# A graph network kernel: the group indices of both edge orders computed during the ranking stage instead of in layer 0's passes

## The diff under test

Tables by chunk, instead of by block, are built behind the counting stage: `cell_from` and `cell_steps` hold one column per chunk, 944 for order a and 944 for order b. To make room for them the conversion of the edge ids becomes a stage of its own. In five of every eight ranking chunks (`IN_TURNS`) the ranking stage makes the indices of four output chunks at once: one comparison 99x512 on VectorE, four products with three columns each on TensorE, one reduction and one sum with limit on VectorE; 490 such turns give 1,960 columns of indices for the 1,888 that are wanted. In layer 0's passes the comparison, the three products and the index sum go, with their semaphores; ScalarE copies the ready column into the fetch's index buffer where it copied it out before, and the lags between stages become shorter. The diff, cut to its core:

```diff
@@ -42,6 +42,9 @@
 
 CHX = -(-((EP + (TPC - 1) * NB * NB + (CE - TPC) * NB) // CE + 1) // 16) * 16
 GX = CHX * P
+IN_TURNS = (0, 2, 3, 5, 6, 7, 1, 4)[0:-(-CHX // 2 // (CH // DEEP))]
+IQ = CH // DEEP * len(IN_TURNS)
...
@@ -106,8 +109,9 @@
         blk_b = sbuf(top, "blk_b", [1, CHX], I32)
         dst_rel = sbuf(top, "dst_rel", [P, CHX * TPC], BF16)
         src_rel = sbuf(top, "src_rel", [P, CHX * TPC], BF16)
-        idx_ab = sbuf(top, "idx_ab", [P, CHX], I32)
-        idx_ba = sbuf(top, "idx_ba", [P, CHX], I32)
+        idx_all = sbuf(top, "idx_all", [P, QUAD * IQ], I32)
+        idx_ab = idx_all[:, 0:CHX]
+        idx_ba = idx_all[:, CHX:2 * CHX]
...
@@ -210,25 +214,57 @@
 
 
         sort = top.enter_context(ExitStack())
-        group_id = sbuf(sort, "group_id", [P, CHX])
-        last_group = sbuf(sort, "last_group", [P, 1])
-        chunk_from = sbuf(sort, "chunk_from", [P, CHX])
-        first_group = sbuf(sort, "first_group", [NB + 1, 2, NB])
-        shift_parts = sbuf(sort, "shift_parts", [NB + 1, 2, NB, 3], BF16)
         with ExitStack() as placing:
             rel2 = sbuf(placing, "rel2", [P, CH * TPC, 2], BF16)
             blk2 = sbuf(placing, "blk2", [P, 2, CH * TPC], BF16)
             iota8 = sbuf(placing, "iota8", [P, NB, TB], BF16)
             upper = sbuf(placing, "upper", [P, P])
             places = sbuf(placing, "places", [P, DEEP, TPC, NB])
+            last_group = sbuf(placing, "last_group", [P, 1])
+            cell_from = sbuf(placing, "cell_from", [NB + 1, QUAD * IQ])
+            cell_steps = sbuf(placing, "cell_steps", [NB + 1, QUAD * IQ, 3], BF16)
...
+                whole8 = sbuf(ctx, "whole8", [P, NB, TB], I16)
+                ids_in, whole_ok, part_ok = sem(ctx, "s_ids"), sem(ctx, "s_whole"), sem(ctx, "s_part")
+                with nc.Block() as block:
+                    @block.sync
+                    def _(sp):
+                        sp.dma_start(ids[:], t["edge_ids"]).then_inc(ids_in, 16)
+                        sp.wait_ge(ids_in, 16)
+                    @block.gpsimd
+                    def _(pool):
+                        pool.iota(whole8[:], [[1, NB], [0, TB]], base=0, channel_multiplier=0,
+                                  allow_small_or_imprecise_dtypes=True).then_inc(whole_ok, 1)
+                    @block.vector
+                    def _(dve):
+                        dve.wait_ge(whole_ok, 1)
+                        dve.tensor_copy(iota8[:], whole8[:])
+                        dve.wait_ge(ids_in, 16)
+                        dve.tensor_single_scalar(part[:], ids[:], P.bit_length() - 1,
+                                                 ALU.arith_shift_right).then_inc(part_ok, 1)
+                        dve.wait_ge(part_ok, 1)
+                        dve.tensor_copy(blk2[:], part[:]).then_inc(part_ok, 1)
+                        dve.wait_ge(part_ok, 2)
+                        dve.tensor_single_scalar(part[:], ids[:], P - 1, ALU.bitwise_and).then_inc(part_ok, 1)
+                        dve.wait_ge(part_ok, 3)
+                        dve.tensor_copy(rel2[:].rearrange("p e k -> p k e"), part[:])
+            clear_semaphores()
...
@@ -302,12 +335,13 @@
                                              start=True, stop=True)
                         last.then_inc(m, 1)
                         pe.wait_ge(d, 17)
-                        for s in range(2):
-                            pe.matmul(ps_b[0:NB + 1, s * P:s * P + NB], base[:, s, :], ident[0:NB, 0:NB],
-                                      start=True, stop=True)
-                            last = pe.matmul(ps_b[0:NB + 1, (2 + s) * P:(2 + s) * P + NB], steps[:, s, :],
-                                             ident[0:NB, 0:NB], start=True, stop=True)
-                        last.then_inc(m, 1)
+                        pe.wait_ge(of_ok, 5)
+                        for k, (s, a, z) in enumerate(pieces):
+                            if k:
+                                pe.wait_ge(taken, 2 * k)
+                            pe.matmul(ps_f[0:NB + 1, 0:z - a], base[:, s, :], of_block[:, s, a:z], start=True, stop=True)
+                            pe.matmul(ps_g[0:NB + 1, 0:z - a], steps[:, s, :], of_block[:, s, a:z],
+                                      start=True, stop=True).then_inc(table_ok, 1)
...
+                        dve.memset(cell_from[:], 0.0)
+                        dve.memset(cell_steps[:], 0.0)
+                        dve.tensor_scalar(is_last[:], node_id[0:NB, 0:1], float(NB - 1), FAR, ALU.is_equal,
+                                          ALU.mult).then_inc(of_ok, 1)
...
@@ -384,11 +413,30 @@
                         dve.tensor_tensor(steps[:, :, 1:], delta[:, :, 1:], delta[:, :, 0:NB],
                                           ALU.subtract).then_inc(d, 1)
                         dve.tensor_scalar(places[0:NB, DEEP - 1, TPC - 1, :], base[:, 0, 0:NB], float(TPC), None, ALU.mult)
-                        dve.wait_ge(m, 5)
-                        tables = ps_b[0:NB + 1, :].rearrange("k (w s b) -> k w s b", w=2, s=2)
-                        dve.tensor_copy(first_group[:], tables[:, 0, :, 0:NB])
-                        dve.tensor_copy(shift_T[:], tables[:, 1, :, 0:NB]).then_inc(turned_ok, 1)
-                        split(dve, shift_T[:], lambda k: shift_parts[:, :, :, k], turned_ok, 1)
+                        dve.wait_ge(of_ok, 1)
+                        dve.tensor_scalar(chunk_past[:], chunk_end[:], is_last[:], None, ALU.add).then_inc(of_ok, 1)
+                        for s in range(2):
+                            dve.tensor_scalar(of_block[:, s, :], chunk_id[0:NB, :], chunk_start[:, s:s + 1], None, ALU.is_ge)
+                        dve.wait_ge(of_ok, 2)
+                        for s in range(2):
+                            last = dve.tensor_scalar(past_it[:, s, :], chunk_id[0:NB, :], chunk_past[:, s:s + 1], None,
+                                                     ALU.is_ge)
+                        last.then_inc(of_ok, 1)
+                        dve.wait_ge(of_ok, 3)
+                        for s in range(2):
+                            dve.tensor_tensor(of_block[:, s, :], of_block[:, s, :], past_it[:, s, :],
+                                              ALU.subtract).then_inc(of_ok, 1)
+                        for k, (s, a, z) in enumerate(pieces):
+                            c, n = s * CHX + a, z - a
+                            dve.wait_ge(table_ok, k + 1)
+                            dve.tensor_tensor(cell_from[:, c:c + n], ps_f[0:NB + 1, 0:n], chunk_from[0:NB + 1, a:z],
+                                              ALU.subtract).then_inc(taken, 1)
+                            dve.tensor_copy(shift[:, 0:n], ps_g[0:NB + 1, 0:n]).then_inc(taken, 1)
+                            dve.wait_ge(taken, 2 * k + 2)
+                            dve.tensor_tensor(shift[0:1, 0:n], shift[0:1, 0:n], chunk_from[0:1, a:z],
+                                              ALU.add).then_inc(cut_ok, 1)
+                            split(dve, shift[:, 0:n], lambda i: cell_steps[:, c:c + n, i], cut_ok, 6 * k + 1)
...
@@ -408,6 +456,8 @@
                 picked = sbuf(ctx, "picked", [P, 2, TPC, NB])
                 place_of = sbuf(ctx, "place_of", [P, DEEP, TPC])
                 slot = sbuf(ctx, "slot", [P, DEEP, TPC], I32)
+                ge = sbuf(ctx, "ge_s", [NB + 1, RING, QUAD * P], BF16)
+                shifts = sbuf(ctx, "shifts_s", [P, DEEP, QUAD])
...
                 rec_chunks = t["edge_rec"].rearrange("(c p j) w -> c p (j w)", p=P, j=TPC)
+                XI = TPC * NB
+                def index_of(u, r):
+                    return u // DEEP * (QUAD * len(IN_TURNS)) + QUAD * IN_TURNS.index(r)
                 rows_a = edges_a.rearrange("g (j w) -> (g j) w", j=TPC)
...
@@ -475,6 +531,13 @@
                                 for k in range(j + 1):
                                     last = pe.matmul(ps_u[r % 2][0:NB, j * NB:(j + 1) * NB], on_dst[:, r, :, k],
                                                      on_src[:, r, :, k], start=k == 0, stop=k == j)
+                            if r in IN_TURNS:
+                                x = index_of(u, r)
+                                for i in range(QUAD):
+                                    last = pe.matmul(ps_u[r % 2][:, XI + 3 * i:XI + 3 * i + 3],
+                                                     ge[:, r % RING, i * P:(i + 1) * P],
+                                                     cell_steps[:, bass.ds(x + i, 1), :].rearrange("k o w -> k (o w)"),
+                                                     start=True, stop=True)
                             last.then_inc(U_ok, 1)
...
@@ -507,6 +570,11 @@
                         dve.sem_inc(picked_ok, 2)
 
                         def one_hots(c, u, r):
+                            if r in IN_TURNS:
+                                dve.tensor_tensor(ge[:, r % RING, :].rearrange("k (i p) -> k i p", i=QUAD),
```

(124 more changed lines are left out.)

24 lines of the change are left out of this document (1 added, 23 removed).

## The computation

```python
def _L0_gnn_ref(h, attn_w, src, dst):
    s_src = h @ attn_w[:d]
    s_dst = h @ attn_w[d:]
    e = s_src[src] + s_dst[dst]
    e = jnp.where(e >= 0, e, LEAKY_SLOPE * e)
    m = jax.ops.segment_max(e, dst, num_segments=N)
    ex = jnp.exp(e - m[dst])
    denom = jax.ops.segment_sum(ex, dst, num_segments=N)
    alpha = ex / denom[dst]
    return jax.ops.segment_sum(h[src] * alpha[:, None], dst, num_segments=N)
...
x = _layernorm(x + _L0_gnn_ref(x, L0_gnn_attn_w, src, dst), axis=-1)
x = _layernorm(x + _L1_gnn_ref(x, edge_index, edge_attr_16, ...), axis=-1)
x = _layernorm(x + _L2_gnn_ref(x, edge_index, edge_attr_2, ...), axis=-1)
x = _layernorm(x + _L3_gnn_ref(x, L3_gnn_W, L3_gnn_b, src, dst), axis=-1)
```

## Where the time went without the edit

| what | value |
|---|---|
| median of 3 runs | 22592.48 us (22586.84 to 22594.14) |
| the profiled execution: its own time, its span | 22611.42 us, 22609.0 us |
| TensorE, VectorE, ScalarE, GpSimd busy over the span | 83%, 68%, 27%, 47% |
| mean granted TensorE clock | 0.791 of full speed |
| indirect stores of the ranking stage (line 442) | 3136, 974 ns each, 3053.3 us busy; idle before them 1574.9 us, 1543.0 us of it ended by GpSimd's own issue |
| indirect fetches of the source pass (line 640) | 944, 945 ns each, 892.5 us busy; idle before them 1107.4 us |
| indirect fetches of the destination pass (line 769) | 944, 945 ns each, 892.4 us busy; idle before them 1011.4 us |

### One profiled run, no edit

The page is one execution under the profiler, slowest core; times in us unless marked ns, Lnnn a source line. Parts: engine busy times, 40 slices in busy tenths (PEclk is TensorE's granted clock), DMA queues, the critical chain, the costliest instruction groups (busy, mean ns, idle before and its releaser), DMA issues. The chain is left out here.

```text
span 22609.0 us, 673722 instructions
## 1 busy us (share of the span) xinstructions
PE 18726.0 (83%) x174034; PEld 16031.5 (71%) x174035; DVE 15296.9 (68%) x37510; ACT 6135.0 (27%) x21497; POOL 10585.4 (47%) x12591
## 2 busy tenths in 40 slices
PE   9888888878877778988889999778999997778533
PEld 9777777756667776776777777666999996555322
DVE  7666666655568888875555555665888876656665
ACT  0111111112224542223443333112333331124211
POOL 0677777744444446650013333772222237700475
PEclk9555555555559999999999999998999999955555
DMA  2011111122234454453457777333233321222223
GB/s 118 23 26 26 26 26 26 26 51 64 64 79 132 132 131 120 124 104 149 183 196 229 230 230 210 99 100 55 84 84 84 84 74 49 49 53 83 75 70 57
DMA packets 2158240, 2163.03 MB, mean 96 GB/s; under 512 B 365594, under 2 KB 1863514, under 8 KB 2150490
## 3 DMA queue, kind: packets, MB, share of 16 engines
q1 hardware_dynamic: 1634906, 1330.94, 19.2%
q0 software_dynamic: 387328, 769.26, 14.6%
q10 hardware_dynamic: 135936, 61.93, 1.0%
HBM read 1330.55 MB, written 830.18 MB: 96 GB/s over the span
## 5 line engine op out<-in xcount | busy, mean ns | idle before, releaser
L442 POOL DMA_INDIRECT edges_a<-rec_s,slot x3136 | 3053.3, 974 | 1574.9 <-issue 1543.0
L1402 POOL DMA_INDIRECT rows<-flow_src,idx x944 | 906.8, 961 | 3063.6 <-ACT idx L1412 3036.1
L494 PE MATMUL ps_l<-places,onT_s 98*128 98x98 f32 x6272 | 1929.5, 452 | 0.0
L1238 POOL DMA_INDIRECT rows_xd<-x_src,idx_xd x944 | 999.3, 1059 | 1629.6 <-ACT idx_xd L1248 1424.4
L494 PEld LDWEIGHTS ps_l<-places,onT_s 98*128 98x128 f32 x6272 | 1720.4, 335 | 33.3 <-issue 0.2
L1733 PE MATMUL ps_v<-w_lo,U_lo 128*128 128x160 f32 x7552 | 1721.4, 310 | 0.0
L1735 PE MATMUL ps_v<-w_hi,U_hi 128*128 128x160 f32 x7552 | 1642.6, 299 | 0.0
L812 PE MATMUL ps_s_sa<-ident,rows_sa 128*128 128x128 f32 x7552 | 1137.8, 296 | 378.2 <-DVE s_max L863 303.0
L640 POOL DMA_INDIRECT rec_sb<-edges_a,idx_sb x944 | 892.5, 945 | 1107.4 <-ACT src_rel L654 738.8
L769 POOL DMA_INDIRECT rows_sa<-s_src_rows,idx_sa x944 | 892.4, 945 | 1011.4 <-DVE idx_sa L602 584.3
L541 DVE TENSOR_TENSOR picked<-ps_l,on_src_s 128x392 f32<-128x392 f32 x784 | 444.4, 567 | 1342.2 <-PE ps_l L496 1342.2
(11 more groups left out here) (279 smaller groups left out, 49908.1 us busy)
## 6 DMA issues: line engine op xcount, KB each, us to landing
flow_src<-rows_fs SPq DMA_DIRECT2D x944, 256.0 KB
onT<-dst_one_hots SPq DMA_DIRECT2D x1888, 128.0 KB
flow_back<-H SPq DMA_DIRECT2D x944, 130.0 KB
dst_one_hots<-onT_sa SPq DMA_DIRECT2D x944, 128.0 KB
onT_e<-dst_one_hots SPq DMA_DIRECT2D x944, 128.0 KB
rec<-edges_a SPq DMA_DIRECT2D x1888, 64.0 KB
x_src<-rows_xs SPq DMA_DIRECT2D x944, 96.0 KB
s_src_rows<-rows_sb SPq DMA_DIRECT2D x944, 66.0 KB
```

Source lines behind the costliest of these rows:

```text
L442: pool.indirect_dma_start(rows_a, bass.IndirectOffsetOnAxis(ap=slot[:, r, j:j + 1], axis=0), rec[:, r, j, :], None).then_inc(scattered[r], 16)
L494: pe.matmul(ps_l[r % 2][:, j * NB:(j + 1) * NB], onT[:, r % RING, j * P:(j + 1) * P], before, start=True, stop=False)
L1238: pool.indirect_dma_start(rows[:, r].rearrange("p j w -> p (j w)"), None, source, bass.IndirectOffsetOnAxis(ap=idx[:, r, :], axis=0)).then ...
L1402: pool.indirect_dma_start(rows[:, r, :], None, flow_src, bass.IndirectOffsetOnAxis(ap=idx[:, r, :], axis=0)).then_inc(rows_in[r], 16)
```

## Measured

New time over old: 0.9726, so faster.

The kernel after takes 21974.52 us (median of 4 runs, 21961.12 to 21978.69) against 22591.22 us before (22586.84 to 22594.14): ratio 0.9726, 95% interval 0.9711 to 0.9742, so 617 us less. It is faster, by less than the 760 us that were forecast.

The account below looks back on a forecast made before the run. It took ranking as bound by GpSimd's stores, the source pass by TensorE's order and the destination pass mostly by VectorE's index. Its terms, 65 - 825 = -760 us, gave 21,830 us, range 21,480 to 22,250.

Parts of the forecast that it names:

- The source pass: Layer 0's source pass: TensorE's order is the limit; dropping the shift products takes 0.45 us off 944 chunks, 425 us.
- The destination pass: Layer 0's destination pass: the fetch mostly waits for VectorE's index; dropping comparison and index sum saves 400 us.
- capped the gain at 0.42 us per chunk: Destination pass: comparison 0.33 us and index sum about 0.22 go, but only 0.42 counted, since TensorE's products come next.
- The 2.16 us per chunk: Destination pass: the time per chunk before the change, of which the comparison was put at 0.33 us.
- the step that failed: Ranking stage: a turn's added TensorE (0.6 us) and VectorE (1.1 us) work fits under 5.1 us per chunk; 20 us allowed.
- The tables: Before the ranking stage: larger tables and the extra stage boundary were allowed 45 us.
- The way to a slower kernel: Ranking turns serialise TensorE and VectorE, about +415 us; with weak pass gains, about 22,900 us; slower had chance 0.07.
- the fetches' round trip: Source pass, part of the slower case: the fetches' round trip binds, so it stays at 2.08 us per chunk.

## Afterwards

### Why the forecast of the direction was right, and where its sum was off

The main cause of the result: with ready indices layer 0's two passes are shorter by 526 and 388 us, 914 together, and the ranking stage, which makes the indices, is longer by 243 us. With 38 us for the larger tables and 17 us less elsewhere, that is the difference of 650 us between the profiled executions, 617 between the medians.

**The source pass.** The forecast said that TensorE's order limits it, and took 425 us off for the three products that go. It fell by 526 us, from 1964.9 to 1438.6. With three idle products per chunk put back on TensorE alone it rose to 1869.3, which is 431 us; with the comparison and the sum put back on VectorE alone it stayed at 1442.4. So the term was right for the products, and about 98 us of the gain were given back by neither engine's work. By subtraction they go to the waits and lags around the products, which the forecast left nearly at nothing, but no run put these back, and TensorE's idle time does not show them: it was 371 of 1,970 us before and 362 of 1,860 with the products put back.

**The destination pass.** The forecast said that the comparison and the sum on VectorE limit it, and took 400 us. It fell by 388 us. VectorE's two operations put back alone took back 257 us, the three products alone 4, both together 252. The size was right, but some 130 us of it were given back by neither engine's work. Most of that was idle time of VectorE: it stood idle for 199 of 1,880 us before, and for 97 of 1,740 with its two operations put back without the waits. That the waits, releases and lags of the old chain made it idle is argued by subtraction. The forecast capped the gain at 0.42 us per chunk, since TensorE's products would limit next; that was not it, since the kernel after took three more products per chunk on TensorE without loss. The 2.16 us per chunk that the forecast named are too long, because the window of 8,000 to 8,590 us runs past the pass, whose last fetch began at 8546.8; the pass's own figure is 2.00 us, and no term hangs on it.

**The ranking stage: the step that failed.** The forecast added up the new work of a turn (a ranking chunk in which indices are made), found that TensorE and VectorE still fit under the 5.1 us that GpSimd's stores need per chunk, and allowed 20 us for the stage. The room was there: TensorE kept 119 us of idle time in 590 us, VectorE 166. But the stage is bound by GpSimd's stores, and the forecast took their length as given. It is not: a store that starts inside a run of VectorE's one-hots and comparisons, which have two inputs in SBUF and follow each other without a gap, is held until the run ends (one such store took 1.97 us instead of 0.96). The new comparison stood directly ahead of two such one-hots and made a run of 0.62 us into one of 1.23 us. The mean store went from 974 to 1051 ns, and 3136 times 77 ns are 242 us. With the comparison made by four operations with one SBUF input each, the mean store was 974 ns and the stage 4009.1 us, against 4007.3 before and 4250.4 after. With the same two-input comparison merely set apart from the one-hots, the stage took 4097.9 us. VectorE's busy time in the stage was about the same in these two kernels and in the kernel after (3,034 to 3,068 us).

The page "SBUF — State Buffer" of the Trainium skill, section "Who interferes with whom", states that a VectorE instruction with two SBUF inputs contends with a GpSimd instruction that reads SBUF, and one with at most one SBUF input outside the two-port modes does not. The first statement agrees with the stores held by the comparison and the one-hots, and the second with the 589 stores that began inside the sum with one input in PSUM, none of them lengthened by more than 0.03 us. Against the first stands the index sum of a turn, 0.21 us long and with two inputs in SBUF, which held none of 139 stores in the kernel with the one-input comparison. By this rule the comparison's form could have been suspected ahead of time; its price, 77 ns per store, is known from the trace alone.

**The tables.** For the larger tables behind the counting stage and the extra stage boundary for the edge ids the forecast allowed 45 us; the two together took 38.3 us.

**The way to a slower kernel** that the forecast named, TensorE and VectorE made to wait for each other in each turn, did not occur: VectorE's wait for TensorE's look-up and TensorE's wait for ScalarE's cast were still there as idle time (166 and 119 of 590 us), and GpSimd's idle time was its own issue, 131.7 of 132.9 us. Nor did the fetches' round trip hold the source pass, whose fetches went from 2.08 us apart to 1.53.

In sum the forecast time was 145 us too low: 223 us were missing in the ranking stage, and 101 us too few were taken off the source pass; the other terms are smaller, and 33 us are the difference between the profiled executions and the medians.

### What to carry to other kernels

Where a stage is bound by GpSimd's indirect transfers, spare time on VectorE is not free: look whether an operation to be put there reads two SBUF tensors, and what stands next to it, because the cost grows faster than the length of the uninterrupted run. A per-partition scalar in place of a broadcast second tensor took the whole cost away here, and an operation that reads PSUM set between two such operations took more than half of it. When work is moved between stages, put each engine's share back alone, on idle data, before the gain is credited to an engine; here a fifth of the one pass's gain and a third of the other's were given back by neither engine's work, and are left, by subtraction, to the hand-overs between them.

### What the runs showed of the hardware

An indirect store of this kernel, issued by GpSimd, was open to being held only near its start: one that began 0.27 us ahead of two one-hots kept its 0.96 us although they ran wholly inside it, while one that began 0.08 us into a comparison took 1.97 us. A short two-input operation held none: in the kernel with the one-input comparison, 139 stores were 0.13 us past their start inside the 128x4 index sum (0.21 us, two inputs in SBUF), and none was lengthened by more than 0.03 us; no run tells whether its form or its length is the reason. An operation of 0.55 us with one input in SBUF, the reduction that makes `place_of`, held none of 143 stores in the kernel after.

In the ranking stage and in the source pass the granted clock stayed at 0.50, which is 1.2 GHz, before and after, and in the destination pass it was 0.97 before and 0.99 after, which is nearly 2.4 GHz. The source pass so lost three of its 19 products per chunk and 27% of its time without a change of the clock.
